# Unread matmuls before a load, and other steps for two pieces of side work, in a two-layer graph attention kernel

## What was changed

Unread matmuls are put on TensorE: seven in front of the last chunk's part of group 0's guard sums, four behind it, and eight behind the turn of the sums. The guard sums of group 1 move from step 16 to step 20, their copy and turn from 20 to 24, and VectorE's part from step 24, two pieces a step, to step 27, three pieces a step. The pieces of `other_queries` move from steps 9, 12, 15 and T + 10 to T + 22 to steps 16, 18, 20, T + 6 to T + 14 and T + 19.

```diff
@@ -54,6 +54,7 @@
     LATE = (0, 1, G - 1)
     DEN_AT = 15
     GUARD_SUMS_AT, KEEP_SUMS_AT, TURN_GUARD_AT = 16, 20, 20
+    SECOND_SUMS_AT, KEEP_SECOND_AT, TURN_SECOND_AT, SECOND_GUARD_AT = 20, 24, 24, 27
     GUARD_AT = (17, 24)
     S_AT, KEEP_S_AT = (16, 24), (20, 28)
     U_AT, KEEP_U_AT = (24, 28), (27, 31)
@@ -62,7 +63,7 @@
     CUT_AT, EXP_NEG_AT = 21, 22
     SQUARES_AT = 27
     WEIGHTS_AT = 14
-    OTHERS_AT = (9, 12, 15, T + 10, T + 12, T + 13, T + 14, T + 16, T + 17, T + 18, T + 20, T + 21, T + 22)
+    OTHERS_AT = (16, 18, 20) + tuple(range(T + 6, T + 15)) + (T + 19,)
     NEAR = 3
     TURN_ROWS_AT, KEEP_ROWS_AT = 0, 2
     ROWS_AT, VAR_AT, KEYS_AT, LAST_KEYS_AT = 26, 3, 9, 8
@@ -713,7 +714,7 @@
                     keep_attended(n - 1)
                 if 0 < n < G and jt == KEEP_DEN_AT:
                     keep_sums(guard=None if n in LATE else n + 1, den=n - 1)
-                if n in LATE and jt == KEEP_SUMS_AT:
+                if n in LATE and jt == (KEEP_SUMS_AT if n > 0 else KEEP_SECOND_AT):
                     keep_sums(guard=n + 1)
                 if n == 0 and jt == SUM_AT + QUADS:
                     keep_sum()
@@ -1236,7 +1237,10 @@
                 if jt >= DEN_AT:
                     next(dens_ahead, None)
                     next(dens_ahead, None)
-                if n < G and jt >= due(GUARD_AT, n):
+                if n == 0 and jt >= SECOND_GUARD_AT:
+                    for _ in range(3):
+                        next(guards, None)
+                if 0 < n < G and jt >= due(GUARD_AT, n):
                     next(guards, None)
                     if n in LATE:
 
@@ -1264,7 +1268,7 @@
 
         @block.tensor
         def _(pe):
-            def guard_sums(m, half=None):
+            def guard_sums(m, half=None, chunk=None):
 
 
                 n, part = min(m, G), part_of(m)
@@ -1279,6 +1283,8 @@
                     pe.wait_ge(neg_made, G)
                 tiles = TILES[part]
                 here = tiles if half is None else tiles[0:T // 2] if half == 0 else tiles[T // 2:]
+                if chunk is not None:
+                    here = tiles[chunk * CT:(chunk + 1) * CT]
                 for jt in here:
                     if part == 0 and jt == 0:
                         pe.wait_ge(weights_made, 1)
@@ -1294,6 +1300,11 @@
                 if here[-1] == tiles[-1]:
                     last.then_inc(guard_done, 1)
 
+            def keep_going(count):
+
+                for _ in range(count):
+                    pe.matmul(acc[1][:, :], ones_b[:, :], u_rows[:, 1, :], start=True, stop=True)
+
             def turn_sums(c):
 
                 pe.wait_ge(sums_kept, c + 1)
@@ -1456,9 +1467,9 @@
                         guard_sums(n + 1, half=0)
                 if 0 < n < G and jt == TURN_DEN_AT:
                     turn_sums(den_copy(n - 1))
-                if n in LATE and jt == GUARD_SUMS_AT:
+                if n in LATE and jt == (GUARD_SUMS_AT if n > 0 else SECOND_SUMS_AT):
                     guard_sums(n + 1)
-                if n in LATE and jt == TURN_GUARD_AT:
+                if n in LATE and jt == (TURN_GUARD_AT if n > 0 else TURN_SECOND_AT):
                     turn_sums(guard_copy(n + 1))
                 if n < NEAR - 1 and jt == due(S_AT, n):
                     spread_s(n + 1)
@@ -1496,9 +1507,14 @@
                                  start=True, stop=True)
             last.then_inc(primed, 1)
             pe.matmul(sums[:, :], ones_b[:, :], u_rows[:, 1, :], start=True, stop=True)
-            guard_sums(0)
+            pe.wait_ge(rows_kept, 1)
+            for chunk in range(CHUNKS):
+                if chunk == CHUNKS - 1:
+                    keep_going(7)
+                guard_sums(0, chunk=chunk)
+            keep_going(4)
             turn_sums(guard_copy(0))
-
+            keep_going(8)
             spread_u(0)
             for k in range(0, G * T, 2 * QUADS):
                 n, jt = divmod(k, T)
```

## The program it belongs to

```python
def _L0_gnn_ref(item_embs, entity_embs, adj, W, a):   # layer 1 is alike, on its own rows
    Wh = item_embs @ W
    We = entity_embs @ W
    scores = (Wh @ a1)[:, None] + (We @ a2)[None, :]
    e = jnp.where(scores > 0, scores, ALPHA * scores)
    e = jnp.where(adj > 0, e, NEG_BIG)
    attention = jax.nn.softmax(e, axis=1)
    h_prime = attention @ entity_embs + item_embs
    return jax.nn.elu(h_prime)
...
x = _layernorm(x + _L0_gnn_ref(x, L0_gnn_entity_embs, adj, L0_gnn_W, L0_gnn_a), axis=-1)
x = _layernorm(x + _L1_gnn_ref(x, adj, L1_gnn_W, L1_gnn_a), axis=-1)
```

## Baseline

| | us |
|---|---|
| time, median of 3 runs | 354.91 (354.41 to 355.33) |
| the profiled execution's own time | 357.35 |
| its span on the slowest core (core 1) | 355.6 |
| spans of the eight cores | 349.5 to 355.6 |
| TensorE busy on core 1 | 306.1 |
| VectorE busy | 282.4 |
| ScalarE busy | 222.3 |
| mean granted TensorE clock, cores 0 to 7 | 0.962, 0.949, 0.990, 0.986, 0.951, 0.956, 0.960, 0.989 |

### One profiled run, no edit

How to read it: one execution, slowest core, us unless ns; L and a number is a source line. 1 busy time by engine, 2 the same in 40 slices (tenths; PEclk the granted TensorE clock), 3 DMA queues, 4 the chain that set the end, 5 groups by cost and what they waited for, 6 DMA issues and landing times.

```text
span 355.6 us, 5623 instructions; the slowest of 8 cores (349.5 to 355.6 us)
## 1 busy us (share of the span) xinstructions
PE 306.1 (86%) x1929; PEld 88.5 (25%) x1929; DVE 282.4 (79%) x562; ACT 222.3 (63%) x435; POOL 140.8 (40%) x202
## 2 busy tenths in 40 slices
PE   3251379899899999999999999999999998998990
PEld 2010112222222322222222222222222222422340
DVE  2682258489988699979979997998999989879815
ACT  0020165569577777777867787786779866776730
POOL 8860000021424742845384284608425741634001
PEclk9995558999999999999999999999999999999997
DMA  7999999999999996699299769930000000000000
GB/s 161 157 160 172 171 169 178 174 191 171 173 174 167 166 182 128 112 173 194 50 166 161 153 100 177 182 77 3 1 0 3 0 2 0 2 1 1 2 0 15
DMA packets 6490, 37.95 MB, mean 107 GB/s; under 512 B 746, under 2 KB 1150, under 8 KB 2238
## 3 DMA queue, kind: packets, MB, share of 16 engines
q0 software_dynamic: 4608, 33.56, 55.2%
q1 hardware_dynamic: 1854, 4.04, 5.1%
HBM read 71.01 MB, written 0.14 MB: 200 GB/s over the span
## 4 chain that ended last, share of the span: by engine, by line
PE 46%; DVE 23%; DMA 14%; issue 10%; ACT 3%; POOL 2%; POOLq 0%; another core or an unknown queue 0%; ACTq 0%; DVEq 0%
PE acc L1339 22%; DVE score L932 15%; DMA edges<-in_adj_dram 10%; PE sums L1352 9%; PE score L1318 7%; DMA x<-in_nodes_dram 4%; PE sums L1290 3%; ACT probs L588 2%; PE acc L1309 1%; DVE logs L871 1%; DVE logs L864 1%; PE acc L1290 1%; PE acc L1373 1%; DVE u_wide L906 1%; DVE u_whole L898 1%
## 5 line engine op out<-in xcount | busy, mean ns | idle before, releaser
L932 DVE SCALAR_TENSOR_TENSOR score<-s_row,nd_col,edges 128x512 f32<-128x512 f32 x288 | 221.4, 805 | 29.7 <-ACT probs L588 25.4
L588 ACT ACTIVATE probs<-score,d_col 128x512 f32<-128x512 f32 x288 | 183.5, 690 | 66.7 <-PE score L1318 66.5
L1339 PE MATMUL acc<-probs,values 128*64 128x512 f32 x576 | 143.4, 617 | 0.0
L1352 PE MATMUL sums<-probs,den_ones 128*9 128x512 f32 x576 | 69.3, 594 | 0.0
L1318 PE MATMUL score<-u_rows,ones_b 32*128 32x512 bf16 x288 | 55.1, 393 | 10.4 <-DVE score L932 8.0
L1339 PEld LDWEIGHTS acc<-probs,values 128*64 128x64 f32 x576 | 35.6, 138 | 59.9 <-issue 47.7
L390 POOL DMA_DIRECT2D edges<-in_adj_dram x32 | 17.9, 575 | 76.3 <-DVE score L932 75.5
L1318 PEld LDWEIGHTS score<-u_rows,ones_b 32*128 32x128 bf16 x288 | 13.3, 91 | 90.1 <-DVE score L932 60.5
L1290 PE MATMUL sums<-edges,guard_weights 128*8 128x512 bf16 x192 | 13.6, 398 | 13.0 <-DMA edges<-in_adj_dram 12.5
L463 POOL TENSOR_TENSOR stats<-stats,half_neg 128x4 f32<-128x4 f32 x7 | 9.4, 1349 | 31.5 <-DVE stats L1153 31.5
L647 ACT COPY sums_sb<-sums 128x512 f32<-128x512 f32 x11 | 6.5, 592 | 24.2 <-PE sums L1290 21.4
(11 more groups left out here) (209 smaller groups left out, 274.6 us busy)
## 6 DMA issues: line engine op xcount, KB each, us to landing
edges<-in_adj_dram POOLq DMA_DIRECT2D x32, 1024.0 KB, 27.6
s_row<-far_rows_dram SPq DMA_DIRECT2D x5, 256.0 KB, 5.8
values<-in_entities_dram SPq DMA_DIRECT2D x1, 1024.0 KB, 8.4
x<-in_nodes_dram SPq DMA_DIRECT2D x1, 640.0 KB, 18.1
nodes_T_sb<-in_nodes_T_dram SPq DMA_DIRECT2D x3, 128.0 KB, 13.3
x<-in_nodes_dram SPq DMA_DIRECT2D x1, 256.0 KB, 14.0
x<-in_nodes_dram SPq DMA_DIRECT2D x1, 128.0 KB, 21.3
out_dram<-values SPq DMA_DIRECT2D x1, 128.0 KB, 1.7
```

The lines of the kernel that those rows point to most:

```text
L588: nc.scalar.activation(probs[:, k % PROBS, :], score[k % BANKS][:, :], ACT.Exp, bias=d_col[:, layer_of(n), jt:jt + 1], scale=BIG).then_inc ...
L932: dve.scalar_tensor_tensor(out=score[k % BANKS][:, :], in0=s_row[:, n % 2, :], scalar=nd8_col[:, layer_of(n), jt:jt + 1], in1=edges[:, edg ...
L1339: ins = pe.matmul(acc[m % 2][h:h + HALF, :], values[layer_of(n)][:, jt, :], probs[:, k % PROBS, :], start=k < first_step(m) + 2, stop=k >= ...
L1352: last = pe.matmul(sums[q * QUAD:q * QUAD + WINDOWS + 1, :], den_ones[:, :], probs[:, (b * QUADS + q) % PROBS, :], start=b * QUADS == firs ...
```

## Forecast, written ahead of the run

Loads were taken to bound the touched stage, TensorE the later groups. 3.2 us of delay less 1.5 us of removed stalls is 1.7 us; less a little made good, 1.3 us slower: 356.2 us, range 352.7 to 358.2 us.

## Timing with the edit

New time over old: 1.006, so slower.

| | kernel before | changed kernel |
|---|---|---|
| time, median | 355.01 us (354.41 to 355.33, 4 runs) | 357.20 us (356.54 to 357.41, 4 runs) |
| the profiled execution's own time | 357.35 us | 356.54 us |
| span of the slowest core in it | 355.6 us (core 1) | 354.7 us (core 3) |
| spans of all cores | 349.5 to 355.6 us | 352.5 to 354.7 us |

The ratio is 1.006 with a 95% interval of 1.0041 to 1.0079. The profiled execution of before took longer than its timed ones, as on core 1 the last chunk of group 1 came at 66.10 us, and on the other seven at 59.6 to 61.8 us.

What follows compares the result with a forecast made beforehand.

Steps and rivals of the forecast that it cites:

- the gain at step 29: Up to TensorE's fill of step 29: 2.2 us less work behind the chunk, 1.5 us of stall, so 0.7 us stay.
- the delay at step 47: Score 47 comes at about 95 us, behind VectorE's wait for `x`, some 3.2 us behind TensorE's old course.
- the gain at step 58: VectorE's stall of 0.58 us at step 58 goes, since no projection pieces are left there.
- what is made good after it: VectorE makes good a little, which takes the sum from 1.7 us to 1.3 us slower.
- A faster clock or fewer waits before the landing of group 1's last chunk: Before 66.10 us on core 1 these can't move the end by themselves, as everything later hangs on that landing.
- The moved guard sums of group 1: Three fills and two counts (0.39 and 1.90 us) are done before the chunk lands; after 1.5 us of stall, 0.7 us stay.
- The load of `x`: 640 KB, issued once group 1's last chunk has landed, take 18.1 us and land at about 84.8 us.
- The row of pieces and scores: On VectorE behind the landing at 84.8 us: nine pieces, 4.1 us in all, and nine scores at 0.7 us.
- The wait of 0.93 us at step 50: This stall, put down to VectorE, goes, since no projection pieces are left at step 50.

## Afterwards

### Why the prediction was right, and which of its steps missed

Forecast was 356.2 us, 1.3 us slower, with a range of 352.7 to 358.2 us; measured were 357.2 us, 2.2 us slower. Direction and main cause came as forecast, and four terms of the sum were off: the gain at step 29 (0.7 us forecast, 0.56 measured), the delay at step 47 (3.2 us forecast, 3.7 to 4.3 measured), the gain at step 58 (0.58 us forecast, none measured), and what is made good after it.

The main cause: the pieces of VectorE that project the last 640 KB of `x` were moved from step 42 on to step 38 on, and the load lands between the two. In the changed kernel the first of these pieces waits 0.6 to 3.7 us on every core (3.67 us on the slowest), the row of pieces and scores behind it holds up TensorE, and later work is bound by TensorE, so the delay stays. From that landing to the end it takes 273.5 to 273.6 us on seven of the eight cores, however long the wait before it. With this move alone, on the kernel before, the time was 357.45 us beside 355.49 us; with the changed kernel's other parts kept and nine of the ten pieces begun four steps later, at step 42, it was 355.56 us.

- A faster clock or fewer waits before the landing of group 1's last chunk were not to move the end by themselves. Right for this change. Without the unread matmuls the time was 357.25 us, with them 357.20 us, although they moved group 0's first fills: 1 us forward on four cores, not at all on three, and 0.8 us back on one. The unread matmuls were counted only as a help, and can delay too. With the late wait gone, in the kernel that had the last ten pieces back at their old steps, TensorE no longer waited for the chunk on seven of eight cores, and came to it an estimated 2 us late on the slowest. So work ahead of a landing can still lose time, once it is late for it.
- The moved guard sums of group 1 were to leave 0.7 us at step 29. They left 0.56 us (9.31 against 8.75 us behind the chunk). What the prediction had not seen is that the two waits that the move makes, 0.48 and 0.83 us, are followed by a fall of the granted clock on five of eight cores, at a cost of some 1.6 us. In the changed kernel VectorE's wait for `x` hides it: the five cores with the fall have the same 273.5 to 273.6 us behind the landing of `x` as two of those without. With the last ten pieces back at their old steps (356.10 us, where 354.5 us were expected) the trace shows the slow counts on five cores and the late TensorE in place of the gain; neither was taken away by itself. With the pieces in a row from step 42 on, the slow counts were on two of eight cores, and on three cores without them 0.6 to 0.7 us of gain stood to the end (288.7 or 288.8 us from the chunk's guard sums on, against 289.3 to 289.5 us).
- The load of `x` was to land 18.7 us behind the chunk. It landed 19.3 us behind it on the slowest core (81.22 against 61.96 us) and 18.7 us on another.
- The row of pieces and scores was to take 4.1 us and nine times 0.7 us behind that landing, 10.4 us, and took 10.4 us (81.22 to 91.60 us). But TensorE's fill of step 47 was to be 3.2 us late, and was 3.7 us late on one core and 4.3 us on the slowest. This term was sized too small, by 1.1 us on the slowest core: 0.2 us since the prediction took 95 us for 84.8 + 10.4; 0.6 us since the load landed later; and 0.3 us since the sixteen counts (1.90 us) stand between the fills of steps 45 and 47, so that the fill of 47 ended 0.7 us behind its score, and a fill at once behind its score ends some 0.4 us behind it.
- The wait of 0.93 us at step 50 was to vanish, as no pieces are left there. It did as a wait of its own, and the fill of step 50 came 0.84 us nearer to that of step 47 than before. But the chain of the slowest core runs on VectorE from the landing at 81.22 us to the score of step 50, which ended at 94.5 us, and TensorE's fill follows at 94.55 us. So up to step 50 VectorE sets the time, and what the counts add at step 47 is not what is carried on.
- The wait of 0.58 us at step 58 was to vanish too, and a little more was to be made good later. This step failed: the wait is 0.56 to 0.58 us in every kernel. It was put down to the projection pieces, but it comes from VectorE's first guard pieces of group 2 (101.41 to 103.72 us on the slowest core), which stand ahead of that step's score and were not moved. After it only some 0.2 us are made good.

On core 2, where the load landed as early as forecast, these terms give 3.66 - 0.84 = 2.8 us, of which 2.6 us are left at the end, where the prediction had 1.3. The measured time rose by less, 2.2 us. A part of this can be that three of the eight cores before had a fall of the clock of their own, behind a wait of 1.7 to 2.5 us for the chunk, which cost them 1.6 us (10.9 against 9.3 us up to the fill of step 29); how much it adds to the median of the slowest core was not measured. So the forecast came within 1 us in part by luck: its sum was half of what like cores show.

### What to carry to other kernels

Side work that reads a load is placed against the landing of the load, not against the free time of its engine. A piece moved ahead of the landing turns an in-order engine's lead into a wait for everything behind it; so look first at how long before its reader each load landed, which a row without a wait doesn't tell. Where the bound is a load that doesn't depend on the engines, time won ahead of it is not won: compare two traces from the landing on, not from the start.

### What the runs showed of the hardware

A small load beside a large one takes far longer than its bytes. While the 640 KB were under way in the changed kernel, core 3, the queues moved this (packets, MB, share of 16 engines):

```profile
q0 software_dynamic: 360, 2.62, 80.7%
q1 hardware_dynamic: 224, 0.79, 19.2%
```

The software queue, with the adjacency chunks, moved 2.62 MB in 360 packets and the hardware queue, with `x` and a 128 KB load ahead of it, 0.79 MB in 224 packets, so 7.3 KB to a packet against 3.5 KB. At 184 GB/s in all, 0.79 MB alone would be 4.3 us; it took 18.7 us. The Trainium skill, on the page "DMA: Bandwidth & Descriptors", section "Queues, rings and completion order", says that each DMA engine goes round the queues that have work, a packet at a time. In this trace the counts are 1.6 to one and not one to one, and no run here shows the turns themselves.

TensorE's clock can fall behind short waits. In the four kernels with the guard sums of group 1 at step 20, every core has waits of 0.48 and 0.83 us with 1.5 us of work between them. On 17 of these 32 cores the sixteen counts behind them take 3.1 to 3.6 us, and 1.90 or 1.91 us on the other 15. In the two kernels with the guard sums at step 16, which have neither wait there, the same counts take 1.90 or 1.91 us on all 16 cores. What decides between the cores is not shown. The Trainium skill, on the page "TensorE: Matmul & The Clock Gate", section "Part 1: The HAM clock gate", says that the slow state is the default and that activity lifts it. The trace of the fall agrees with the second part: with TensorE busy for 3.69 and 4.00 us of two stretches of 4 us, the granted clock goes from 0.60 to 0.97.

The granted clock in the record is not always what the matmuls show. On core 2 of the kernel before, TensorE's timeline and the windows of the same time:

```profile
44.87 3.68 PE L1339 MATMUL acc<-probs,values 128*64 128x512 f32 x8
...
49.02 2.12 PE L1339 MATMUL acc<-probs,values 128*64 128x512 f32 x8
```

```profile
44.00:48.00 4.00, 4.00 (x12) 1.01 (x11) 3.45 (x6) 2.31 (x5) 0.00 (x0) 1.00 0.99 182
49.00:52.00 3.00, 3.00 (x22) 0.91 (x23) 2.58 (x6) 2.35 (x4) 0.00 (x0) 1.00 1.02 167
```

Eight matmuls of the same line and shape take 3.68 and then 2.12 us, and the record has a granted clock of 1.00 in both stretches. In the changed kernel such a group took 3.68 us on core 5, at 84.63 us, where the record has 0.50. The duration of like instructions is the surer reading.
